# The opening of a fused mixture and attention kernel: setup split by halves, hi*hi products first

### Which function is being tuned?

```python
def soft_moe(x):                       # x: 2048 x 256 of one batch
    x = layernorm(x) * norm_g + norm_b
    se = (layernorm(slot_embeds) * slot_g + slot_b) * scale     # 16*64 slots x 256
    logits = x @ se.T                                           # 2048 x 1024
    slots = softmax(logits, over tokens).T @ x
    h = gelu(slots @ Wg + bg) * (slots @ Wu + bu)               # per expert, 256 -> 512
    return softmax(logits, over slots) @ (h @ Wd + bd)

def attention(x):                      # chunks of 32 tokens, decaying mask, no softmax
    S = (x Wq^T)(x Wk^T)^T * mask
    return sigmoid(x Wg^T) * (S (x Wv^T)) @ Wo^T + x

x = x + 0.5 * soft_moe(layernorm(x))
x = x + attention(layernorm(x))
x = x + 0.5 * soft_moe(layernorm(x))
```

### What was edited?

Aggregates and deviations of group 0 are taken by two tiles at a time; one tile of the embeddings' half 0 is normalised on GpSimd and one of x, in place of two, on ScalarE. The gains are computed on VectorE, and the first slot weights are written by ScalarE. TensorE runs the hi*hi products of units 0 to 3 for both slices ahead of all products with low parts, and no warm-up stands behind the tokens' transposes (the earlier one has 8 in place of 6). Unit 4 too has hi*hi first. Units 6 and 7 go to PSUM banks 4 and 5. The product of the attention's weights q and k and the transposes of v come ahead of half 1 of the embeddings, and token group 1 is turned behind unit 5 in place of unit 6.

```diff
         steps.append(("logits", layer, u))
-        if layer or u >= FIRST:
+        if layer or u >= 2 * HC:
...
-    steps = [("setup", 0), ("slot_stats", 0, 0), ("warm_up", 0, 10), ("first_stats", 0), ("slot_norm", 0, 0), ("vectors", 0), ("warm_up", 0, 6), ("gains", 0)]
-    steps += [("token_stats", 0, 0), ("decay_terms", 0), ("shift_rows", 0), ("slot_transpose", 0, 0), ("token_norm", 0, 0), ("slot_weights", 0, 0), ("slot_weights", 0, 1)]
-    steps += [("token_transpose", 0, 0), ("warm_up", 0, 4), ("first_parts", 0), ("shift_rows_out", 0), ("decay_logs", 0), ("decay_sum", 0),
+    steps = [("setup", 0), ("slot_stats", 0, 0), ("warm_up", 0, 10), ("slot_norm", 0, 0), ("first_stats", 0), ("vectors", 0), ("warm_up", 0, 8)]
+    steps += [("token_stats", 0, 0), ("gains", 0), ("slot_transpose", 0, 0), ("token_norm", 0, 0), ("slot_weights", 0, 0), ("decay_terms", 0), ("slot_weights", 0, 1)]
+    steps += [("token_transpose", 0, 0), ("first_highs", 0), ("shift_rows", 0), ("first_parts", 0), ("shift_rows_out", 0), ("decay_logs", 0), ("decay_sum", 0),
               ("slot_stats", 0, 1), ("decay", 0), ("slot_shift", 0, 0)]
     steps += [("slot_norm", 0, 1), ("logit_out", 0, 0), ("logit_out", 0, 1), ("token_stats", 0, 1)]

-    after = {3: [("slot_transpose", 0, 1)] + [("attention_weights", 0, n) for n in range(len(WA))] + [("setup_weights", 0, 1), ("logit_out", 0, 2), ("logit_out", 0, 3)]
-             + [("attention_out", 0, n) for n in range(len(WA))] + [("slot_shift", 0, 1)],
-             4: [("token_norm", 0, 1)], 5: [("token_stats", 0, 2)],
-             6: [("token_transpose", 0, 1), ("token_parts", 0, 1)],
+    after = {3: [("attention_weights", 0, 0), ("attention_weights", 0, 1), ("slot_transpose", 0, 1), ("attention_weights", 0, 2), ("attention_weights", 0, 3)]
+             + [("logit_out", 0, 2), ("logit_out", 0, 3), ("setup_weights", 0, 1)]
+             + [("attention_out", 0, n) for n in range(len(WA))] + [("token_norm", 0, 1), ("slot_shift", 0, 1)],
+             5: [("token_transpose", 0, 1), ("token_parts", 0, 1), ("logit_out", 0, 4), ("token_stats", 0, 2)],
+             6: [("logit_out", 0, 5)], 7: [("logit_out", 0, 6), ("logit_out", 0, 7)],
...
     def logit_bank(f, u):
+        if f == 0 and u in (6, 7):
+            return q_banks[u - 6]
...
+        def slot_norm(f, h):
+            if h == 0:
+                t = HC - 1
+                pool.wait_ge(su_rstd_done, 1)
+                pool.tensor_scalar(emb[:, t, :], emb[:, t, :], su_mv[:, t, 0:1], su_rstd[:, t:t + 1], ALU.subtract, ALU.mult).then_inc(emb_tile_done, 1)
...
+        def deviations(begin, end, count):
+            tiles = slice(begin, end)
+            pool.tensor_scalar(var_eps[:, 0, tiles], mv[:, 0, tiles, 1], 1.0 + EPS, EPS * EPS, ALU.mult, ALU.add).then_inc(var_done, 1)
+            pool.wait_ge(var_done, count)
+            pool.tensor_tensor(rstd[:, 0, tiles], var_eps[:, 0, tiles], minus_half[:, 0:end - begin], ALU.pow).then_inc(rstd_done, 1)
+
+        def first_stats(f):
+            pool.wait_ge(mv_done, GT // 2)
+            deviations(0, GT // 2, 1)
+
         def token_stats(f, g):

-            n, tiles = f * NG + g, slice(g * GT, (g + 1) * GT)
+            n = f * NG + g
             pool.wait_ge(mv_done, GT * (n + 1))
-            pool.tensor_scalar(var_eps[:, 0, tiles], mv[:, 0, tiles, 1], 1.0 + EPS, EPS * EPS, ALU.mult, ALU.add).then_inc(var_done, 1)
-            pool.wait_ge(var_done, n + 1)
-            pool.tensor_tensor(rstd[:, 0, tiles], var_eps[:, 0, tiles], minus_half[:, 0:GT], ALU.pow).then_inc(rstd_done, 1)
+            deviations(g * GT + (0 if n else GT // 2), (g + 1) * GT, n + 2)
...
+        def slot_gains(f):
+            dve.wait_ge(vectors_done, 1)
+            for to, column in ((gains, slot_gain), (offsets, slot_offset)):
+                dve.scalar_tensor_tensor(out=to, in0=gain, scalar=scale, in1=column, op0=ALU.mult, op1=ALU.mult).then_inc(gains_done, 1)
...
         def slot_weights(f, n):
+            if n == 0:
+                return
             h, k = divmod(n, KD)
             half = slice(h * HALF, (h + 1) * HALF)
-            if n == 0:
-                dve.wait_ge(gain_step, 3)
...
-                dve.wait_ge(slot_weights_done, n + 1)
+                if n == 0:
+                    dve.wait_ge(weights_out, 1)
+                else:
+                    dve.wait_ge(slot_weights_done, n)
                 dve.wait_ge(emb_hi_done, n + 1)
                 dve.tensor_tensor(emb_lo[:, k, half], weights[:, k, half], rd(emb_hi[:, k, half]), ALU.subtract).then_inc(emb_lo_done, 1)
+            for k in range(KD):
                 if h == 0:
                     dve.wait_ge(xT_hi_done, k + 1)
...
+            dve.wait_ge(stats_done, GT // 2)
+            for t in range(GT // 2):
+                dve.bn_aggr(mv[:, 0, t, :], stats[:, 0, t, :]).then_inc(mv_done, 1)
...
-            dve.wait_ge(rstd_done, n + 1)
+            dve.wait_ge(rstd_done, n + 2 if n else 1)
             if f == 1:
                 dve.wait_ge(base_done, g + 1)
-            if n == 0:
-                rest = slice(GT // 2, GT)
-                dve.scalar_tensor_tensor(out=neg_mean[:, :], in0=mv[:, 0, rest, 0], scalar=-1.0, in1=rstd[:, 0, rest],
-                                         op0=ALU.mult, op1=ALU.mult).then_inc(neg_mean_done, 1)
-            for t in range(GT if n else GT // 2):
+            group = n
+            for t in range(GT if n else GT - 1):
+                if group == 0 and t == GT // 2:
+                    dve.wait_ge(rstd_done, 2)
+                    dve.scalar_tensor_tensor(out=neg_mean[:, 0:1], in0=mv[:, 0, GT - 1:GT, 0], scalar=-1.0, in1=rstd[:, 0, GT - 1:GT],
+                                             op0=ALU.mult, op1=ALU.mult).then_inc(neg_mean_done, 1)
...
                 act.wait_ge(neg_mean_done, 1)
-                for t in range(GT // 2, GT):
-                    last = act.activation(xn[:, t, :], xn[:, t, :], ACT.Identity, bias=neg_mean[:, t - GT // 2:t - GT // 2 + 1],
-                                          scale=rstd[:, 0, t:t + 1])
-                last.then_inc(xn_rest_done, 1)
+                act.activation(xn[:, GT - 1, :], xn[:, GT - 1, :], ACT.Identity, bias=neg_mean[:, 0:1], scale=rstd[:, 0, GT - 1:GT]).then_inc(xn_rest_done, 1)
...
+        def slot_weights(f, n):
+            if n == 0:
+                act.wait_ge(gains_done, 2)
+                act.wait_ge(emb_tr, 1)
+                act.activation(weights[:, 0, 0:HALF], bank[2][:, :], ACT.Identity, bias=offsets[:, 0:1], scale=gains[:, 0:1]).then_inc(weights_out, 1)
+
         def setup_weights(f, h):

             half = slice(h * HALF, (h + 1) * HALF)
             for k in range(KD):
                 n = h * KD + k
-                act.wait_ge(slot_weights_done, n + 1)
+                if n == 0:
+                    act.wait_ge(weights_out, 1)
+                else:
+                    act.wait_ge(slot_weights_done, n)
                 act.activation(emb_hi[:, k, half], weights[:, k, half], ACT.Copy).then_inc(emb_hi_done, 1)
+            for k in range(KD):
                 if h == 0:
                     act.wait_ge(xT_tr, k + 1)
                     act.activation(xT_hi[:, 0, k, :], tr_banks[k][:, :], ACT.Copy).then_inc(xT_hi_done, 1)
...
+        def first_highs(f):
+
+            pe.wait_ge(weights_out, 1)
+            pe.wait_ge(slot_weights_done, 1)
+            for k in range(KD):
+                pe.wait_ge(emb_hi_done, k + 1)
+                pe.wait_ge(xT_hi_done, k + 1)
+                for sc in range(HC):
+                    pe.matmul(bank[sc][:, :], emb_hi[:, k, sc * P:(sc + 1) * P], xT_hi[:, 0, k, :], start=k == 0, stop=False, skip_group_check=True)
+
+        def first_lows():
+            for k in range(KD):
+                pe.wait_ge(emb_lo_done, k + 1)
+                pe.wait_ge(xT_lo_done, k + 1)
+                for sc in range(HC):
+                    cols = slice(sc * P, (sc + 1) * P)
+                    pe.matmul(bank[sc][:, :], emb_hi[:, k, cols], xT_lo[:, 0, k, :], start=False, stop=False, skip_group_check=True)
+                    mm = pe.matmul(bank[sc][:, :], emb_lo[:, k, cols], xT_hi[:, 0, k, :], start=False, stop=k == KD - 1, skip_group_check=True)
+                    if k == KD - 1:
+                        mm.then_inc(logit_mm, 1)
+
         def logits(f, u):
             sc, g = ORDER[f][u]
+            if f == 0 and u < HC:
+                if u == 0:
+                    first_lows()
+                return
             if f == 1 and u == 0:
                 pe.wait_ge(emb_back, 2 * DMA)
             if f == 1 and u == 0:
                 pe.wait_ge(s_masked, NG)
             if f or u:
                 pe.wait_ge(xT_lo_done, KD * (f * NG + g + 1))
-            if f and u >= 2 or u >= FIRST + 2:
+            if f and u >= 2 or u >= 2 * HC + 2:
                 pe.wait_ge(logit_out, f * UNITS + u - 1)
-            elif f == 0 and u >= FIRST:
```

(56 more changed lines are left out.)

### What did one profiled run look like?

One profiled execution on the slowest core, in us unless ns is written; L12 is line 12 of the kernel. 1 busy time (PEld: TensorE's weight loads), 2 busy tenths in 40 slices (PEclk: granted clock), 3 DMA queues, 4 the chain that ended last, 5 costly groups with the idle time before them and its releaser, 6 DMA issues.

```text
span 485.9 us, 7734 instructions; the slowest of 8 cores (484.0 to 485.9 us)
## 1 busy us (share of the span) xinstructions
PE 472.0 (97%) x2863; PEld 364.2 (75%) x2863; DVE 304.2 (63%) x571; ACT 282.7 (58%) x495; POOL 145.0 (30%) x192
## 2 busy tenths in 40 slices
PE   4999999999999999999999999999999999999996
PEld 3877888876666457999888988888788666554696
DVE  3989898753566284796447768766773345644243
ACT  3777685676676343961453545458667868635260
POOL 4214927863333000175002200010475433310000
PEclk9799999999999999999999999999999999999999
DMA  7980408005889995900001100250440378899602
GB/s 195 315 311 0 174 7 254 1 1 175 259 260 267 320 289 186 321 6 1 1 0 45 45 0 1 85 174 1 133 128 1 108 221 250 237 322 298 210 1 87
DMA packets 44153, 69.17 MB, mean 142 GB/s; under 512 B 2236, under 2 KB 26100, under 8 KB 43092
## 3 DMA queue, kind: packets, MB, share of 16 engines
q1 hardware_dynamic: 44096, 68.67, 45.0%
q10 hardware_dynamic: 20, 0.00, 0.0%
HBM read 62.38 MB, written 6.29 MB: 141 GB/s over the span
## 4 chain that ended last, share of the span: by engine, by line
PE 88%; ACT 4%; DVE 3%; DMA 1%; issue 1%; POOL 1%; SPq 0%
PE bank L1251 15%; PE bank L1253 14%; PE bank L1252 14%; PE bank L1418 10%; PE bank L1463 6%; PE bank L1343 5%; PE bank L1482 5%; PE bank L1483 5%; PE bank L1484 5%; PE bank L1447 2%; ACT lt L1167 2%; PE bank L1560 2%; DMA xn<-in_L_attn_x 1%; PE bank L1408 1%; PE bank L1304 1%
## 5 line engine op out<-in xcount | busy, mean ns | idle before, releaser
L693 POOL TENSOR_SCALAR xs_hi<-xn 128x256 fp32r<-128x256 f32 x64 | 40.5, 632 | 115.5 <-PE bank L1253 110.7
L879 DVE TENSOR_TENSOR ep_lo<-bank,ep_hi 128x512 fp32r<-128x512 f32 x64 | 44.0, 688 | 43.2 <-ACT ep_hi L1127 43.1
L1101 ACT ACTIVATE lt<-bank,slot_shift 128x512 f32<-128x512 f32 x64 | 43.9, 689 | 30.5 <-PE bank L1253 30.5
L1418 PE MATMUL bank<-w_gate_up,slots 128*64 128x512 f32 x256 | 58.0, 593 | 0.0
L1251 PE MATMUL bank<-ep_hi,xs_hi 128*128 128x512 f32 x128 | 55.7, 435 | 0.9 <-DVE ep_lo L879 0.3
L1482 PE MATMUL bank<-eo,c_hi 128*128 128x258 f32 x192 | 54.8, 285 | 0.0
L1483 PE MATMUL bank<-eo,c_hi 128*128 128x256 f32 x192 | 54.1, 282 | 0.0
L1484 PE MATMUL bank<-eo,c_lo 128*128 128x258 f32 x192 | 54.0, 281 | 0.0
L1127 ACT ACTIVATE ep_hi<-bank 128x512 fp32r<-128x512 f32 x64 | 38.1, 595 | 24.9 <-PE bank L1343 24.7
L1251 PE MATMUL bank<-xT_hi,emb_hi 128*128 128x512 f32 x128 | 51.5, 402 | 0.7 <-DVE xT_lo L843 0.7
L695 POOL TENSOR_TENSOR xs_lo<-xn,xs_hi 128x256 fp32r<-128x256 f32 x64 | 50.5, 789 | 5.3
(11 more groups left out here) (179 smaller groups left out, 981.3 us busy)
## 6 DMA issues: line engine op xcount, KB each, us to landing
w_gate_up<-in_L_ffn_Wg SPq DMA_DIRECT2D x32, 512.0 KB, 7.4
w_gate_up<-in_L_ffn_Wu SPq DMA_DIRECT2D x32, 512.0 KB, 9.2
w_down<-in_L_ffn_Wd SPq DMA_DIRECT2D x32, 512.0 KB, 10.1
xres<-in_L_attn_x SPq DMA_DIRECT2D x4, 512.0 KB, 11.5
xn<-in_L_attn_x SPq DMA_DIRECT2D x3, 512.0 KB, 9.7
embedding_parts<-emb_hi SPq DMA_DIRECT2D x1, 1024.0 KB, 7.5
embedding_parts<-emb_lo SPq DMA_DIRECT2D x1, 1024.0 KB, 10.1
attention_weight_parts<-new_hi SPq DMA_DIRECT2D x1, 1024.0 KB, 4.4
```

The source lines that it names most:

```text
L879: dve.tensor_tensor(ep_lo[n % 2][:, :], v_banks[n % 2][:, :], rd(ep_hi[n % 2][:, :]), ALU.subtract).then_inc(e_lo_done, 1)
L1101: act.activation(lt[:, g, sc, :], logit_bank(f, u)[:, :], ACT.Identity, bias=slot_shift[:, sc:sc + 1]).then_inc(logit_out, 1)
L1418: mm = pe.matmul(to[j * S:(j + 1) * S, :], slots[:, k, e * S:(e + 1) * S], w_gate_up[GU_PLACE[e]][:, half, k, :], start=False, stop=k == K ...
```

### How long did it take before?

| what | value |
|---|---|
| time, median of 3 runs | 488.52 us (488.52, 487.39, 506.93) |
| the profiled execution's own time | 487.66 us |
| its span on the slowest core, core 3 | 485.9 us (all cores 484.0 to 485.9) |
| busy share of the span: TensorE, VectorE, ScalarE, GpSimd | 97%, 63%, 58%, 30% |
| TensorE busy by slices of 12.1 us, tenths | 4 in the first, 9 in all others but the last (6) |
| VectorE busy in the same first four slices, tenths | 3, 9, 8, 9 |
| mean granted TensorE clock of core 3 | 0.9 and 0.7 in the first two slices; over the whole span 0.993, the other cores 0.999 or 1.000 |
| chain that ended last, by engine | PE 88%, ACT 4%, DVE 3%, DMA 1% |

### Faster or slower?

The edit hardly moved the run time (+0.21%).

The changed kernel took 489.61 us (median of 17 runs, lowest 488.15). Against the kernel before, run beside it, the ratio is 1.0021, 95% interval 1.0012 to 1.0031: 1.0 us slower, where 1.2 us faster was forecast. In some executions (10 of the 17 of the kernel before beside it) a few cores ran at a mean granted clock of about 0.94 or less over the whole span (about 503 us and more), and in all 14 executions of the two experiments that turn the shift rows early (medians 505.9 and 505.4 us) four to eight cores did, so those two have no comparable time and are read by the spans of their other cores; whether the early rows bring this on is open.

A forecast was written before the change was run, and what follows sets the result against it. Outside its first 28 us the kernel was taken as bound by TensorE (97% busy), so only setup losses could be won: 0.9 + 0.3 = 1.2 us, from 487.9 to 486.7 us, range 485.0 to 488.4.

The forecast's parts named there:

- The first half ends 1.2 to 1.7 us earlier: On the way to unit 0: the first half of the products, ending at 22.51 us before, ends 1.2 to 1.7 us earlier.
- The embeddings' second half is ready when TensorE comes to it: On the way to unit 4: transposes at about 23.5 us instead of 22.5, unit 4 ending near 27.8 instead of 28.7.
- Group 1 turned two units ahead takes one wait of 0.3 us away: At token group 1, turned two units ahead of its first product: one of two waits for xT_lo goes, 0.3 us won.
- The strongest way to the other side: Second half's weights late on VectorE through late transposes; unit 4 starts at 28.5 us, not 27.2; 489.2 us; no separate chance.
- What the setup wins or loses is passed on whole by the TensorE-bound rest: After the setup: the TensorE-bound rest passes on the whole 1.2 us won.
- The tile given to GpSimd adds nothing to x's chain: In the setup, on the way to unit 0: GpSimd's tile is ahead of x's chain and adds nothing to it.

### Why was the prediction wrong?

**The main cause.** The changed kernel is 1.0 us slower (ratio 1.0021, interval 1.0012 to 1.0031), where 1.2 us faster was forecast, because of two things that the forecast did not price, each a side effect of the new order on TensorE's queue. The first acts on every core: the transposes that turn the shift rows (rows that the slots' embeddings are later multiplied with) went behind the eight hi*hi products. ScalarE copies these rows ahead of a logarithm in its queue, so the logarithm, GpSimd's decay sum that waits for it and, behind that sum in GpSimd's queue, the power that normalises half 1 of the slots' embeddings (their second four tiles, which unit 4 of the logits is the first to use) all came late (half 1's negated means 10.2 us behind x's, 8.4 before), and VectorE lost 1.6 us (busy 2.64 us of 4.50, 4.21 before). With that one step moved to the front of the changed kernel, cores recorded at full clock (above 0.996) went from 485.8 to 484.0 us of span; with it moved late in the kernel before they went from 485.0 to 487.7 us, and the time to 490.44 us. Of the 1.8 us in the first, 1.2 are on the way from x's negated means to the end of the logits (54.8 to 53.6 us), on cores whose TensorE ran at full pace in both; some 0.45 of these are the rows' own transposes, which no longer stand in front of the products with low parts, and the rest comes through the queues. What is left of the 1.8 was not split; part is likely clock, as the warm-ups put back alone took such cores to 485.4 us. The second acts on the slowest of eight cores: with the four warm-ups behind group 0's transposes gone, 46 of 128 cores lost clock in the setup (13 of 278 before), and in 11 of the 15 comparable executions the slowest core was one of these. With the four warm-ups put back alone the median went from 489.6 to 488.1 us and the ratio to before from 1.0021 to 1.0006 (0.9997 to 1.0015): 0.7 us by the ratios, 1.5 by medians of different series. Leaving them out of the kernel before, and nothing else, made it 0.7 us slower (1.0014, interval 1.0004 to 1.0023).

**Point by point.**

- *The first half ends 1.2 to 1.7 us earlier.* The right way, too large a size. Counted from the second statistics of x, the products of units 0 to 3 end at 11.68 us on core 2, 12.48 before: 0.8 us earlier, although 0.4 us of shift rows now run in between; with these in front they end, on cores at full clock, at 11.0 to 11.2, which is 1.3 to 1.5 us earlier. On core 0, at half clock, they end at 14.15 us: 1.7 us later than before's core 2. The prediction saw that the products would no longer wait for low parts, and priced neither order for a low clock, at which they bind.
- *The embeddings' second half is ready when TensorE comes to it, so its transposes start at about 23.5 and unit 4 ends 0.9 us earlier.* **This is the step that failed.** The prediction counted TensorE's queue alone and took the readiness of half 1 from before. It had all it needed: the diff moves the shift rows, and the plan has the decay sum ahead of half 1's power on GpSimd. The transposes of half 1 came 1.8 us later than before, where 1.0 was forecast, counted from x's negated means (11.7 against 9.9), the low parts 2.0 us later (14.5 against 12.5), and unit 4 ended at 16.4 us, no earlier than the 16.3 to 16.5 before. With the rows in front it ended at 15.2: then about the forecast 0.9 us were won.
- *Group 1 turned two units ahead takes one wait of 0.3 us away, the other stays.* The first half is right, that wait is gone. The other grew from 0.34 to 1.37 us, so the two together went from 0.68 to 1.37. VectorE is nearly gapless up to that point, which fits a wait that is taken from one group and reappears at the next; with the rows in front it was still 1.35 us.
- *The strongest way to the other side: unit 4's weights come late through VectorE, 489.2 us.* Close to what happened in place and size (489.6), with the wrong trigger: GpSimd's power, not the late transposes of TensorE. That the size fits is luck in part, for 0.7 us or more of it came from the clock, which stood in no term. The late transposes became a wait of VectorE only once the rows were moved to the front, and then of 0.7 us.
- *What the setup wins or loses is passed on whole by the TensorE-bound rest.* Right: from the end of the logits to the end of the span the profiled cores of both kernels take 419.0 to 419.8 us.
- *The tile given to GpSimd adds nothing to x's chain.* The statistics' order cost little: with x's first two tiles taken first again on VectorE the ratio to before was 1.0033 (1.0021 to 1.0046), no better than 1.0021. The tile on GpSimd was not tried alone.

**What was right beneath it.** With the shift rows in front the changed setup is worth 1.0 us on cores at full clock (484.0 against 485.0), near the forecast 1.2. That this reaches the time of the slowest core was not shown, as the metric of that kernel could not be compared.

### What carries over to other kernels?

When a diff puts work ahead on a queue that binds, list what now comes behind it and follow each through every in-order queue to the engine that binds next, here from TensorE over ScalarE and GpSimd to VectorE; that last wait was 0.22 us in the kernel before and 1.82 in the changed one. A chain that is gapless on one engine cannot be judged by the waits of another: take its first start and compare that. And fillers that look like waste are to be judged over many cores and executions, since the slowest of eight picks whichever lost its clock: here four transposes were worth 0.7 to 1.5 us in the new order and 0.7 in the old.

### What did the hardware show that was not expected?

- The same loss of clock costs between 0.3 and 2.1 us, by what it falls on. At 0.50 from about 11 to 18 us, on transposes and the first four products, one core of the kernel before ended its logits 0.3 us later than the four cores at full pace (54.6 us behind x's negated means against 54.3 to 54.4). At 0.50 from about 14 to 21 us, on dense products, one of the changed kernel ended them 2.1 us later. At 0.50 from about 15 to 22 us one of the kernel before without its warm-ups ended them 1.7 us later.
- A mean clock hides it. That last core had 0.992 over the span, which is 0.50 for about 7 us.
- The recorded clock misses shorter losses. In the same profile another core was recorded at 1.00 in every stretch, yet its products began 0.43 us apart up to 20.3 us, as on the core at 0.50, where they begin 0.23 us apart at full pace, and its logits ended 1.4 us later. The pace of like instructions was the surer sign.
- The length of TensorE's gaps alone did not tell which core would lose its clock. In the changed kernel one core fell to 0.50 after gaps of 0.54 and 1.27 us, while another kept its full pace through gaps of 1.11 and 1.27 us. So the share over many executions had to.
